# Attention with top-64 selection: staged threshold rounds, a pipeline one tile deeper, and loads in another order

## The chip, the cores and the metric

The program runs on one core of a Trainium2 chip. Its metric is the device time of one execution in microseconds (us). The core has a matmul engine (TensorE, PE in the rows), a vector engine (VectorE, DVE), an activation engine (ScalarE, ACT), GpSimd (POOL) and SyncE (SP), which here issues all the loads and stores (DMAs). The engines run side by side, each in its own fixed order, and wait for each other by semaphores.

## The reference

A transformer block on x of shape 4 x 2048 x 256: half a feed-forward part, attention, half a feed-forward part. In the attention each query keeps only the 64 keys whose index score is highest.

```python
qkv = x @ w_qkv.T + b_qkv                      # Q, K get a rotary embedding
iq = (x @ w_iq.T + b_iq).reshape(B, S, 4, 64)
ik = x @ w_ik.T + b_ik
iw = x @ w_iw.T + b_iw
head_scores = relu(einsum('bqhd,bkd->bhqk', iq, ik))
index_scores = einsum('bhqk,bqh->bqk', head_scores, iw)
_, top_idx = top_k(index_scores, 64)
logits = einsum('bqd,bkd->bqk', Q, K) / 16 + (0 where chosen, else -inf)
out = softmax(logits) @ V @ w_o.T + b_o
```

## The kernel before

The program has a setup, a first phase (feed-forward and all projections, `ffn_project_phase`), the attention phase (`attention_phase`) and a last feed-forward phase. Projections go to DRAM scratch and are loaded again by the attention. Numbers of full precision are kept as a high and a low part, so each product is three matmuls (`three`).

The attention phase works on 64 tiles of 128 queries, 16 tiles for each of 4 batches. For a tile i:

- TensorE makes index scores of 4 heads against 2048 keys in eight score units (`score_unit`, one head and half the keys each) into the two halves of the bank zp, in the order of `UNITS`. A unit needs the relu pass of the unit two before it. ScalarE takes relu (`relu`) and multiplies heads 2 and 1 by the query's head weights `iwp` (`weight`); GpSimd (`weigh`) sums heads 3, 2 and 1 into `u`; VectorE (`scores`) adds head 0 with `iwd`. The index queries `iq`, and the weights `iwp` and `iwd`, have one buffer each, so the next load waits until the last reader is done.
- VectorE finds the 64th score: it takes the best eight of each of 64 groups of 32 keys (`group_best`, 64 MAX8), which are stored rank by rank in `cand`; the best eight of ranks 4 to 8 (`best_of_later_ranks`) join ranks 1 to 3. Then eight rounds (`threshold_round`: MAX8, then MATCH_REPLACE of what was found) over these 200 elements give the 64th.
- ScalarE marks the keys left out (`left_out`) and counts the candidates (`count_candidates`). TensorE sums the counts over the queries (`check`); ScalarE turns the sum into a flag (`check_result`); VectorE reads it (`checked`) and, only where the count isn't exact, selects again over all 2048 scores (`select_again`).
- TensorE makes the logits in four quarters (`logits`, in turn into two banks lp), each masked by VectorE (`mask`, into `pr`). The row's negative maximum (`negative_maximum`) goes to ScalarE for the exponential (`exponentials`). Each quarter is transposed (`transposes`) into the one bank pt, copied by ScalarE (`high`, pTh), its rest taken by VectorE (`low`, pTl), and multiplied with V (`values`) into the one bank op. VectorE makes the result (`output`, x2t), from op, the inverse sum and x1t. x1t and x2t have one buffer each.

Every engine has a function `tile(i, ...)` in which its share for several tiles is interleaved by hand, and a loop over pairs of tiles. The work is spread over three such steps: in step i TensorE makes the score units of tile i+1, the last two quarters of the logits and all transposes and values of tile i-1, and the first two quarters of the logits of tile i. VectorE selects for tile i and masks tile i-1. SyncE's own `tile` fixes the order of the loads; each waits for the semaphore of the last reader, and what stands behind it in SyncE's queue waits too. The index keys `ik` (one buffer for 2048 keys), `kT` and `v` are loaded anew for each batch, kT and v in quarters.

Of the kernel before, what the change touches and what calls it, by code (L numbers as in the profile page):

```python
# [46 lines left out]
SURPLUS = float(P * (NCAND + 1 - 8 - 7))  # L47
# [23 lines left out]
def macaron_kernel(nc, d):  # L71
# [11 lines left out]
    with ExitStack() as outer:  # L83
# [12 lines left out]
        w.epsilon = sb(outer, nc, "epsilon", [P, RT])  # L96
        with ExitStack() as proj:
# [113 lines left out]
def ffn_project_phase(nc, d, w):  # L211
# [6 lines left out]
    with ExitStack() as ctx:  # L218
# [122 lines left out]
        def _(sp):  # L341
# [68 lines left out]

            def body(g, before=2, more=2):
# [20 lines left out]
            load_cs(NG - 1)  # L432
            store_projected(NG - 2)
# [767 lines left out]
def attention_phase(nc, d, w):  # L1201
# [4 lines left out]
    UNITS = [(3, 0), (2, 0), (1, 0), (3, 1), (2, 1), (1, 1), (0, 0), (0, 1)]  # L1206
    NU = len(UNITS)
    with ExitStack() as ctx:
# [11 lines left out]
        ik = buf("ik", [P, SEQ], FP32R)  # L1220
        iq = buf("iq", [P, 2, IH, P], FP32R)
        qT = buf("qT", [P, 2, 2, DC, P], FP32R)
        iwp = buf("iwp", [P, IH])
        iwd = buf("iwd", [P, IH])
# [5 lines left out]
        tie_i = buf("tie_i", [P, HALF], I32)  # L1230
# [5 lines left out]
        cnt = buf("cnt", [P, 1])  # L1236
        marks = buf("marks", [P, NCAND + 1], U8)
# [3 lines left out]
        dve_gate = buf("dve_gate", [1, NKN + 1])  # L1241
# [4 lines left out]
        rsum = buf("rsum_t", [P, 1])  # L1246
# [9 lines left out]
        ik_loaded = count("ik_loaded")  # L1256
        k_loaded = [count(f"k{n}_loaded") for n in range(NKN)]
        v_loaded = [count(f"v{n}_loaded") for n in range(NKN)]
        iq_loaded = count("iq_loaded")
        iwp_loaded = count("iwp_loaded")  # L1260
        iwd_loaded = count("iwd_loaded")
# [24 lines left out]
        pool_step = count("pool_step")  # L1286
        const_set = count("const_set")
# [3 lines left out]
        def _(sp):  # L1291
# [6 lines left out]
            def load_ik(b):  # L1298
                row = at(b * SEQ)
                if positive(b):  # L1300
                    sp.wait_ge(z_done, at(b * TB * NU))
                for part in range(2):
                    sp.dma_start(f32(ik[part * ID:(part + 1) * ID, :]),
                                 d.ik[part, :, bass.ds(row, SEQ)]).then_inc(ik_loaded, 16)
# [11 lines left out]
            def load_v(b):  # L1316
                for n in range(NKN):
# [47 lines left out]
            def tile(i, b, j, parity, started=2, more=2):  # L1365

                if j == 0 and started > 0:
                    load_k(b, (0, 1))
# [4 lines left out]
                if more > 0:  # L1373
                    load_iwd(i + 1)
                if more > 1:
                    if j == TB - 2:
                        load_ik(b + 1)
                    load_iq(i + 2)
# [6 lines left out]
                if j == 0 and started > 0:  # L1385
                    load_v(b)
# [494 lines left out]
```

## Time and profile before

| | |
|---|---|
| median of 3 runs | 2674.55 us (2671.84 to 2677.54) |
| profiled execution | 2676.97 us, span of its profile 2675.1 us |
| busy over the span | PE 2470.2, DVE 2117.2, ACT 1740.3, POOL 1380.0 us |
| attention phase | from about 736 to 2251 us |

Everything below is from the one profiled execution; the first number of a timeline row is its start in us from the start of the span, the second its length. In square brackets stands how long the engine had been idle and what released it. SPq rows are the DMA issues on SyncE's queue, and their length is the issue, not the transfer.

### The profile page before, as it was taken

Reading aid. Unit: us, or ns where it says so; the run is one execution under the profiler, and the core shown is the slowest. Engines: PE = TensorE matmul, PEld = TensorE weight load, DVE = VectorE, ACT = ScalarE, POOL = GpSimd, SP = SyncE. Lnnn points to the kernel's source line nnn. Section 1 sums busy time; section 2 is a strip of 40 time slices with the busy share of each in tenths; the row PEclk is TensorE's granted clock in tenths of the full one; section 3 lists DMA queues with packets and bytes.
Section 4 is the critical chain, followed back from the end, with each engine's and each line's share of the span. In section 5 each row is a group of like instructions: output and inputs, shape, how many; then the busy total and the mean of one; then the engine's idle time right before and its main releaser. Section 6 shows DMA issues by size and latency. Waiting matters only on the chain. (4 is left out here: it accounts for less than half of the span.)

```text
span 2675.1 us, 52310 instructions
## 1 busy us (share of the span) xinstructions
PE 2470.2 (92%) x14188; PEld 2046.9 (77%) x14188; DVE 2117.2 (79%) x8901; ACT 1740.3 (65%) x2193; POOL 1380.0 (52%) x1292
## 2 busy tenths in 40 slices
PE   4999999999649999999999999999999996999999
PEld 3788788887537887778888778887787874888888
DVE  4677877777438999889999899998999994666665
ACT  2445546455347888788888788887888882443433
POOL 0043232332467777777878687777877770000000
PEclk7999999999879999999999999999999998999999
DMA  3164655756751111251111421112411111112121
GB/s 96 56 177 129 177 152 151 188 135 172 197 175 45 47 47 47 52 172 47 47 47 47 152 83 47 47 47 70 159 49 48 47 40 34 56 63 65 60 63 48
DMA packets 231290, 239.60 MB, mean 90 GB/s; under 512 B 43856, under 2 KB 176976, under 8 KB 230736
## 3 DMA queue, kind: packets, MB, share of 16 engines
q1 hardware_dynamic: 231248, 239.10, 31.8%
q8 instruction: 19, 0.31, 0.0%
q14 instruction: 23, 0.19, 0.0%
HBM read 142.43 MB, written 96.60 MB: 89 GB/s over the span
## 5 line engine op out<-in xcount | busy, mean ns | idle before, releaser
L1542 ACT ACTIVATE relus<-zp 128x1024 f32<-128x1024 f32 x512 | 510.4, 1022 | 163.2 <-PE zp L1436 160.5
L1436 PE MATMUL zp<-ik,iq 128*128 128x512 f32 x2048 | 547.0, 405 | 73.3 <-DMA iq<-iq_scratch 68.1
L1436 PEld LDWEIGHTS zp<-ik,iq 128*128 128x128 f32 x2048 | 382.8, 192 | 160.0 <-issue 59.4
L1697 DVE MAX8 cand<-sc 128x8 f32<-128x32 f32 x4096 | 401.8, 191 | 0.0
L1650 POOL TENSOR_TENSOR u<-u,tie 128x512 f32<-128x512 f32 x256 | 327.3, 1300 | 10.7
L1658 POOL TENSOR_TENSOR u<-u,relus 128x512 f32<-128x512 f32 x256 | 328.7, 1307 | 1.1 <-ACT relus L1549 1.1
L1654 POOL TENSOR_TENSOR u<-u,relus 128x512 f32<-128x512 f32 x256 | 326.8, 1299 | 0.0
L1549 ACT ACTIVATE relus<-relus,iwp 128x1024 f32<-128x1024 f32 x256 | 295.2, 1153 | 21.4 <-DMA iwp<-iw_scratch 9.6
L1421 PE MATMUL op<-v,pTh 128*128 128x256 f32 x1024 | 304.3, 297 | 1.5 <-DVE pTl L1681 0.7
L1423 PE MATMUL op<-v,pTh 128*128 128x256 f32 x1024 | 286.1, 279 | 0.0
L1422 PE MATMUL op<-v,pTl 128*128 128x256 f32 x1024 | 285.9, 279 | 0.0
L1421 PE MATMUL lp<-kT,qT 128*128 128x512 f32 x512 | 220.5, 431 | 20.7 <-DVE mx L1752 17.3
L1689 DVE SCALAR_TENSOR_TENSOR sc<-relus,iwd,u 128x1024 f32<-128x1024 f32 x128 | 162.5, 1307 | 65.6 <-ACT relus L1542 46.1
L1752 DVE CUSTOM_DVE_ANT_0 pr<-lp,left 128x512 f32<-128x512 f32 x256 | 176.5, 690 | 47.0 <-issue 47.0
L1093 POOL TENSOR_TENSOR vec<-mvc,epsilon 128x4 f32<-128x4 f32 x16 | 4.5, 283 | 397.0 <-DVE mvc L1122 397.0
L1421 PEld LDWEIGHTS op<-v,pTh 128*128 128x128 f32 x1024 | 192.8, 188 | 17.2 <-DVE pTl L1681 12.6
L1556 ACT ACTIVATE pTh<-pt 128x512 fp32r<-128x512 f32 x256 | 152.0, 594 | 81.5 <-PE pt L1447 81.5
L1422 PE MATMUL lp<-kT,qT 128*128 128x512 f32 x512 | 203.5, 397 | 0.0
L1423 PE MATMUL lp<-kT,qT 128*128 128x512 f32 x512 | 202.7, 396 | 0.0
L1422 PEld LDWEIGHTS op<-v,pTl 128*128 128x128 f32 x1024 | 193.3, 189 | 2.7
L1423 PEld LDWEIGHTS op<-v,pTh 128*128 128x128 f32 x1024 | 192.7, 188 | 0.0
L1644 POOL TENSOR_TENSOR gate<-ones 128x1 f32<-128x1 f32 x128 | 26.1, 204 | 318.9 <-ACT relus L1542 283.2
(202 smaller groups left out, 6518.9 us busy)
## 6 DMA issues: line engine op xcount, KB each, us to landing
iq<-iq_scratch SPq DMA_DIRECT2D x128, 256.0 KB, 3.9
qT<-qT_scratch SPq DMA_DIRECT2D x64, 256.0 KB, 3.8
kT<-kT_scratch SPq DMA_DIRECT2D x64, 256.0 KB, 4.7
v<-v_scratch SPq DMA_DIRECT2D x32, 512.0 KB, 9.3
xaa<-in_x SPq DMA_DIRECT2D x16, 512.0 KB, 3.4
xra<-in_x SPq DMA_DIRECT2D x16, 512.0 KB, 6.2
csa<-in_cs_t SPq DMA_DIRECT2D x16, 512.0 KB, 6.2
x_scratch<-xoa SPq DMA_DIRECT2D x16, 512.0 KB, 5.4
```

What stands on the lines that cost most here:

```text
L1421: pe.matmul(to, lh, rh, start=start, stop=False)
L1422: pe.matmul(to, ll, rh, start=False, stop=False)
L1423: return pe.matmul(to, lh, rl, start=False, stop=stop)
L1436: ins = pe.matmul(zp[:, n % 2, k * KN:(k + 1) * KN], iq[:, part, head, :], ik[:, keys], start=(part == 0), stop=(part == 1))
L1542: act.activation(relus[:, head, keys], zp[:, n % 2, :], ACT.Relu).then_inc(relu_set, 1)
L1549: act.activation(relus[:, head, keys], relus[:, head, keys], ACT.Copy, scale=iwp[:, head:head + 1]).then_inc(weighted, 1)
L1650: pool.tensor_tensor(u[:, ks], u[:, ks], tie[:, k * KN:(k + 1) * KN], ALU.add).then_inc(pool_step, 1)
L1654: pool.tensor_tensor(u[:, ks], u[:, ks], relus[:, 2, ks], ALU.add).then_inc(pool_step, 1)
L1658: ins = pool.tensor_tensor(u[:, ks], u[:, ks], relus[:, 1, ks], ALU.add)
L1689: dve.scalar_tensor_tensor(sc[:, keys], relus[:, 0, keys], iwd[:, 0:1], u[:, keys], ALU.mult, ALU.add).then_inc(s_set, 1)
L1697: n = step(dve.max(ranks[:, g, :], quads[:, g // (BLOCK // GRP), g % (BLOCK // GRP), :, :]))
L1752: dve.tensor_tensor_reduce(out=pr[:, keys], in0=lp[:, n % 2, :], in1=left[:, keys], scale=SCALE, scalar=TAKEN, op0=ALU.subtract, op1=ALU.m ...
```

## The change

1. Threshold rounds. Rounds 0 to 2 look only through the 64 elements of rank 1, rounds 3 to 5 through the 128 of ranks 1 and 2, rounds 6 and 7 through all 200. The best eight of rounds 2, 5, 6 and 7 are kept in `tops`. The last of them is the threshold.
2. Check. The count is now the sum that the pass of the left-out marks gives along the way, and a pass over the 32 elements of `tops` shows whether any of them lies under the threshold. The check sums both with two tiny matmuls, and so waits for the marks (`left_set`).
3. Order. All engines' `tile` are written anew. In step i TensorE makes logits 2 and 3 and all transposes and values of tile i-2, logits 0 and 1 of tile i-1, and scores of tile i+1. The exponential of tile i-2 is in step i. There is one step more at the end.
4. Units run by halves of the keys: heads 3, 2, 1, 0 on the first half, then on the second. `ik` is loaded by halves, each with its own semaphore.
5. Loads. `iq`, `ik`, `iwp`, `iwd` and their semaphores belong to the program, not to the phase, and the first of each is loaded inside the phase before (`load_first_index`). In the first half of tile 0 VectorE does GpSimd's weighing. SyncE's order within a step is new, and `iwp` stands last in it.
6. GpSimd adds 1024 elements at a time, not 512.

The core of the diff (the order of VectorE and GpSimd's code is described or shown below):

```diff
-    UNITS = [(3, 0), (2, 0), (1, 0), (3, 1), (2, 1), (1, 1), (0, 0), (0, 1)]
+    UNITS = [(head, half) for half in range(2) for head in (3, 2, 1, 0)]
     NU = len(UNITS)
+    FIRST_RANK, FIRST_TWO, ALL_RANKS = (8, 8 + NGRP), (8, 8 + 2 * NGRP), (0, NCAND)
+    ROUND_RANKS = [FIRST_RANK] * 3 + [FIRST_TWO] * 3 + [ALL_RANKS] * 2
+    ROUND_TOPS = {2: 0, 5: 1, 6: 2, 7: 3}
...
-            def tile(i, b, j, parity, started=2, more=2):
-
-                if j == 0 and started > 0:
-                    load_k(b, (0, 1))
+            def tile(i, b, j, parity, started=2, more=2, first=False, last=False):
+
+                if more > 0:
+                    load_iwd(i + 1)
+                if j == TB - 2 and not last:
+                    load_ik(b + 1, 0)
+                if j == 1 and not first:
+                    load_v(b, (0, 1))
+                if more > 1:
+                    load_iq(i + 2)
+                if j == TB - 2 and not last:
+                    load_ik(b + 1, 1)
+                if j == 1 and not first:
+                    load_v(b, (2, 3))
+                if more > 0:
+                    load_q(i + 1, 1 - parity)
+                if j == 0 and first:
+                    load_v(b, range(NKN))
+                if j == 0 and not first:
+                    load_k(b, (2, 3))
+                if j == TB - 1 and not last:
+                    load_k(b + 1, (0, 1))
                 if started > 0:
                     load_x1(i - 1)
                 if started > 1:
                     store_x2(i - 2)
-                if more > 0:
-                    load_iwd(i + 1)
...
                 if more > 1:
                     load_iwp(i + 2)
...
+            def tile(i, parity):
+
+                if live(i - 2):
+                    logits(i - 2, parity, (2,))
+                    logits(i - 2, parity, (3,))
+                if live(i - 1):
+                    logits(i - 1, 1 - parity, (0,))
+                if live(i + 1):
                     score_unit(i + 1, 0)
                     score_unit(i + 1, 1)
...
+                if live(i - 2):
+                    transposes(i - 2, 0)
+                if live(i - 1):
+                    logits(i - 1, 1 - parity, (1,))
+                if live(i + 1):
                     score_unit(i + 1, 2)
...
+                if live(i - 2):
+                    transposes(i - 2, 1)
+                    values(i - 2, 0)
+                if live(i + 1):
                     score_unit(i + 1, 3)
+                if live(i - 2):
+                    transposes(i - 2, 2)
+                if live(i + 1):
                     score_unit(i + 1, 4)
...
+                if live(i - 2):
+                    values(i - 2, 1)
+                    transposes(i - 2, 3)
+                if live(i + 1):
                     score_unit(i + 1, 5)
...
+                if live(i - 2):
+                    values(i - 2, 2)
+                if live(i + 1):
                     score_unit(i + 1, 6)
+                if live(i - 1):
+                    check(i - 1)
+                if live(i - 2):
+                    values(i - 2, 3)
+                if live(i + 1):
                     score_unit(i + 1, 7)
```

The order of the queues is shown at three places, as the two programs have it.

SyncE, second step of its loop over pairs of tiles, before. The rows are, in turn, x1t, the store of x2t, iwd, iq, qT and iwp; the names in the brackets are the semaphores waited for (`att_x2_set`: the output is made).

```order
L1358 ISA [waits att_x2_set]
L1358 DMA x1t<-x1_scratch 128x256
L1363 DMA x2_scratch<-x2t 128x256 [waits att_x2_set]
L1344 DMA iwd<-iw_scratch 128x4 [waits att_s_set]
L1328 ISA
L1330 ISA [waits att_z_done]
L1330 DMA iq<-iq_scratch 64x2x512 x2
L1350 DMA qT<-qT_scratch 128x512 [waits att_l_done]
L1337 REGISTER_ALU
L1338 ISA [waits att_u_set]
L1338 DMA iwp<-iw_scratch 128x4
```

And in the changed program, the same step:

```order
L1372 DMA iwd<-iw_scratch 128x4 [waits att_s_set]
L1356 ISA
L1358 ISA [waits att_z_done]
L1358 DMA iq<-iq_scratch 64x2x512 x2
L1378 DMA qT<-qT_scratch 128x512 [waits att_l_done]
L1386 ISA [waits att_x2_set]
L1386 DMA x1t<-x1_scratch 128x256
L1391 DMA x2_scratch<-x2t 128x256 [waits att_x2_set]
L1365 REGISTER_ALU
L1366 ISA [waits att_u_set]
L1366 DMA iwp<-iw_scratch 128x4
```

iwd and iq moved ahead of the load of x1t and the store of x2t, and iwp is now directly behind these two; before, iwd, iq and qT stood between.

ScalarE, in the loop, before: the relu passes (zp), the first weight pass (relus<-relus,iwp, waiting for `att_iwp_loaded`), the exponential (pr).

```order
L1542 ACTIVATE relus<-zp 128x1024 [waits att_u_set]
L1536 REGISTER_ALU
L1542 ACTIVATE relus<-zp 128x1024 [waits att_u_set,att_z_done]
L1547 ISA
L1549 ACTIVATE relus<-relus,iwp 128x1024 [waits att_relu_set,att_iwp_loaded]
L1536 REGISTER_ALU
L1542 ACTIVATE relus<-zp 128x1024 [waits att_u_set,att_z_done]
L1549 ACTIVATE relus<-relus,iwp 128x1024 [waits att_relu_set]
L1560 ACTIVATE pr,rsum_t<-pr,nm 128x2048 [waits att_nm_set]
L1536 REGISTER_ALU
L1539 REGISTER_ALU [waits att_z_done]
L1542 ACTIVATE relus<-zp 128x1024 [waits att_u_set]
```

And in the changed program, from the first relu pass of the newest tile on, with the first two copies of transposed quarters (pTh):

```order
L1580 ACTIVATE relus<-zp 128x1024 [waits att_u_set]
L1591 REGISTER_ALU
L1593 REGISTER_ALU [waits att_pt_done]
L1594 ACTIVATE pTh<-pt 128x512 [waits att_o_done]
L1574 REGISTER_ALU
L1580 ACTIVATE relus<-zp 128x1024 [waits att_u_set,att_z_done]
L1585 ISA
L1587 ACTIVATE relus<-relus,iwp 128x1024 [waits att_relu_set,att_iwp_loaded]
L1591 REGISTER_ALU
L1594 ACTIVATE pTh<-pt 128x512 [waits att_o_done,att_pt_done]
L1574 REGISTER_ALU
```

The weight pass that waits for iwp now stands between the first and the second copy pTh of an older tile; before, it stood ahead of the exponential.

VectorE, in the loop, before, around the output (x2t):

```order
L1752 ISA pr,mx<-lp,left 128x512
L1752 ISA mx 128x1
L1786 MEMSET dve_gate 1x1 [waits att_s_set,att_cnt_set]
L1697 MAX cand<-sc 128x8 x7
L1766 REGISTER_ALU
L1769 ISA [waits att_o_done,att_x1_loaded]
L1771 SCALAR_TENSOR_TENSOR x2t<-op,rinv_t,x1t 128x256 [waits att_dve_step,att_x2_stored]
L1750 REGISTER_ALU
L1751 MEMSET dve_gate 1x1 [waits att_l_done]
L1752 ISA pr,mx<-lp,left 128x512
L1752 ISA mx 128x1
```

And in the changed program (pTl is the rest of a transposed quarter, L1755 and L1760 are the threshold rounds):

```order
L1755 MAX best<-cand 128x8 [waits att_dve_step]
L1760 MATCH_REPLACE cand<-best,cand 128x128 [waits att_dve_step]
L1755 MAX tops<-cand 128x8 [waits att_dve_step]
L1760 MATCH_REPLACE cand<-tops,cand 128x128 [waits att_dve_step]
L1719 REGISTER_ALU [waits att_pth_set]
L1720 TENSOR_TENSOR pTl<-pt,pTh 128x512 [waits att_o_done]
L1810 REGISTER_ALU
L1815 SCALAR_TENSOR_TENSOR x2t<-op,rinv_t,x1t 128x256 [waits att_x2_stored,att_dve_step,att_o_done,att_x1_loaded]
L1755 MAX tops<-cand 128x8 [waits att_dve_step]
L1760 MATCH_REPLACE cand<-tops,cand 128x200 [waits att_dve_step]
L1720 TENSOR_TENSOR pTl<-pt,pTh 128x512 [waits att_o_done,att_pth_set]
```

The output moved from between the first groups and the second mask to behind the rest of the first transposed quarter (pTl), which waits for `att_pth_set`, near the end of the rounds.

## Rows read from the trace of the kernel before

**Rows 1.** Busy time of each engine in a stretch of four tiles.

```profile
core 0: us, PE busy (x) PEld busy (x) DVE busy (x) ACT busy (x) POOL busy (x), PEclk, DMA share, GB/s
1640.00:1729.00 89.00, 87.20 (x491) 71.37 (x492) 82.90 (x441) 77.36 (x89) 70.90 (x65) 1.00 0.19 48
```

**Rows 2.** Timeline of VectorE, the last threshold search of two tiles.

```profile
908.64 0.37 DVE L1712 MAX8 best<-cand 128x8 f32<-128x200 f32 x1
...
930.82 0.37 DVE L1712 MAX8 best<-cand 128x8 f32<-128x200 f32 x1
```

**Rows 3.** Timeline of TensorE, first score matmuls of tiles 3 and 63.

```profile
818.26 2.10 PE L1436 MATMUL zp<-ik,iq 128*128 128x512 f32 x8 [0.15 <-issue]
...
2183.97 2.11 PE L1436 MATMUL zp<-ik,iq 128*128 128x512 f32 x8
```

**Rows 4.** Timeline, last score units of a tile, the iq loads, next first units.

```profile
1612.32 2.10 PE L1436 MATMUL zp<-ik,iq 128*128 128x512 f32 x8
...
1614.59 1.37 SPq L1330 DMA_DIRECT2D iq<-iq_scratch  x2
...
1619.97 2.10 PE L1436 MATMUL zp<-ik,iq 128*128 128x512 f32 x8 [0.49 <-DMA iq<-iq_scratch]
```

**Rows 5.** Timeline, an output and SyncE's DMAs behind it, and a weight pass.

```profile
914.36 0.47 DVE L1771 SCALAR_TENSOR_TENSOR x2t<-op,rinv_t,x1t 128x256 f32<-128x256 f32 x1
...
914.98 1.15 ACT L1549 ACTIVATE relus<-relus,iwp 128x1024 f32<-128x1024 f32 x1
915.02 0.33 SPq L1358 DMA_DIRECT2D x1t<-x_scratch  x1
...
916.22 0.33 SPq L1344 DMA_DIRECT2D iwd<-iw_scratch  x1
```

**Rows 6.** Timeline of one tile: logits, scores, transposes, their copies and rests, values.

```profile
917.62 0.50 PE L1421 MATMUL lp<-kT,qT 128*128 128x512 f32 x1
...
919.12 2.00 PE L1436 MATMUL zp<-ik,iq 128*128 128x512 f32 x8
...
923.95 0.66 PE L1447 MATMUL pt<-ident,pr 128*128 128x128 f32 x4
...
924.64 0.60 ACT L1556 ACTIVATE pTh<-pt 128x512 fp32r<-128x512 f32 x1 [0.27 <-PE pt L1447]
...
925.41 0.68 DVE L1681 TENSOR_TENSOR pTl<-pt,pTh 128x512 fp32r<-128x512 f32 x1
...
926.15 0.66 PE L1447 MATMUL pt<-ident,pr 128*128 128x128 f32 x4
926.56 2.10 PE L1436 MATMUL zp<-ik,iq 128*128 128x512 f32 x8
928.50 0.28 PE L1421 MATMUL op<-v,pTh 128*128 128x256 f32 x1
...
929.92 0.60 PE L1447 MATMUL pt<-ident,pr 128*128 128x128 f32 x4
```

**Rows 7.** Instructions that write cand or best: least, median, most ns.

```profile
L1714 DVE MAX8 best<-cand x448: 356/370/373, 776.0 to 2224.4; 128x8 f32<-128x200 f32 x150
...
L1703 DVE MAX8 cand<-cand x64: 494/495/498, 775.3 to 2217.0; 128x8 f32<-128x320 f32 x64
```

**Rows 8.** The line that loads iwp (L1338), from issue to landing.

```profile
DMA to landing us min/median/max: 1.5/2.1/7.3
```

**Rows 9.** Timeline, the start of the attention phase.

```profile
736.29 1.17 SPq L1303 DMA_DIRECT2D ik<-ik_scratch  x2
...
745.95 4.71 PE L1436 MATMUL zp<-ik,iq 128*128 128x512 f32 x12 [28.95 <-DMA iq<-iq_scratch]
```

**Rows 10.** Timeline of VectorE, the last output of the attention phase.

```profile
2250.26 0.48 DVE L1771 SCALAR_TENSOR_TENSOR x2t<-op,rinv_t,x1t 128x256 f32<-128x256 f32 x1 [1.77 <-PE op L1423]
```

**Rows 11.** Timeline of TensorE after a long and a shorter idle stretch.

```profile
1846.19 3.77 PE L1436 MATMUL zp<-ik,iq 128*128 128x512 f32 x8 [5.03 <-DMA iq<-iq_scratch]
...
2208.65 0.48 PE L1421 MATMUL lp<-kT,qT 128*128 128x512 f32 x1 [2.34 <-DVE mx L1752]
```

**Rows 12.** Busy time by stretch, columns as in rows 1, after the long idle.

```profile
1846.00:1851.00 5.00, 4.80 (x11) 3.80 (x12) 0.54 (x6) 2.02 (x2) 1.33 (x3) 0.50 0.15 44
```

More of the change, by code:

```diff
@@ L1477, in check @@
                 pe.wait_ge(cnt_set, i + 1)
+                pe.wait_ge(left_set, i + 1)
                 if not isinstance(i, int) or i > 0:
                     pe.wait_ge(ptl_set, i * NKN)
-                pe.matmul(pt[0:1, 0:1], cnt[:], ones[:], start=True, stop=True).then_inc(check_done, 1)
-            def tile(i, parity, first=False, more=2):
-                if not first:
-                    check(i - 1)
-                if more > 1:
+                pe.matmul(pt[0:1, 0:1], cnt[:, 0:1], ones[:], start=True, stop=False)
@@ L1487, in tile @@
+                pe.matmul(pt[0:1, 0:1], cnt[:, 1:2], heavy[:], start=False, stop=True).then_inc(check_done, 1)
+            def tile(i, parity):
[5 more added lines that the diff above has]
+                if live(i + 1):
                     score_unit(i + 1, 0)
                     score_unit(i + 1, 1)
-                if not first:
-                    logits(i - 1, 1 - parity, (2,))
@@ L1510, in tile @@
-                if more > 1:
-                    score_unit(i + 1, 6)
-                    score_unit(i + 1, 7)
-                if not first:
-                    values(i - 1, 1)
-                    transposes(i - 1, 3)
-                    values(i - 1, 2)
-                    values(i - 1, 3)
-            pe.wait_ge(const_set, 6)
-            for n in range(NU):
-                score_unit(0, n)
-            tile(0, 0, first=True)
+                if live(i - 2):
+                    values(i - 2, 1)
+                    transposes(i - 2, 3)
@@ L1523, in _ @@
             tile(1, 1)
-            with pe.Fori(1, NT // 2 - 1) as pair:
+            tile(2, 0)
+            tile(3, 1)
+            with pe.Fori(2, NT // 2 - 1) as pair:
                 tile(2 * pair, 0)
@@ L1527, in _ @@
             tile(NT - 2, 0)
[L1528 to L1529 removed]
+            tile(NT - 1, 1)
+            tile(NT, 0)
+            tile(NT + 1, 1)
         @block.scalar
@@ L1611, in _ @@
-            act.wait_ge(const_set, 6)
-            for n in range(NU):
-                relu(0, n)
-                head, half = UNITS[n]
-                if head in (1, 2):
-                    weight(0, head, half)
-            tile(0, 0, first=True)
+                if live(i + 1):
+                    relu(i + 1, 5)
+                    weight(i + 1, 2, 1)
+            act.wait_ge(const_set, 7)
+            tile(-1, 1)
+            tile(0, 0)
             tile(1, 1)
-            with act.Fori(1, NT // 2 - 1) as pair:
+            tile(2, 0)
@@ L1620, in _ @@
+            tile(3, 1)
+            with act.Fori(2, NT // 2 - 1) as pair:
                 tile(2 * pair, 0)
@@ L1826, in _ @@
[L1826 to L1831 removed]
+            tile(NT, 0)
+            tile(NT + 1, 1)
 _OUTS = [((BATCH, SEQ, D), "float32")]
```

371 lines of the change are left out of this document (196 added, 175 removed).

## The prediction

> **What bounds the kernel now.** I read the busy time of each engine by stretch first, then the distance between equal instructions of neighbouring tiles, then the timeline of one tile. The attention phase works through 64 query tiles of 128 queries. In an undisturbed stretch of four tiles TensorE is busy 87.2 of 89 us at the full granted clock, VectorE 82.9 and ScalarE 77.4 [rows 1]. The last threshold searches of tiles 5 and 6 start 22.18 us apart; over several such pairs I take 22.16 [rows 2]. TensorE is nearly full, and an edit gains only if it takes idle time from it. From the first score matmul of tile 3 (818.26) to that of tile 63 (2183.97) it is 1365.7 us [rows 3]; 60 periods are 1329.6, so 36 us are lost at the three changes of batch and on filling the pipeline. These and the late start are what respaced loads can win.
>
> Names: T0 to T3 are the transposes of a tile's four probability quarters (into the one bank pt), H their copies by ScalarE (pTh), R the rests by VectorE (pTl), V0 to V3 the value products, L0 to L3 the logits, S0 to S7 the eight score units of a newer tile. A T can start only when the R before it has emptied pt.
>
> **Single costs.** A MAX8 over 320 elements takes 495 ns, over 200 it takes 370 [rows 7]: 1.04 ns an element. Rounds 0 to 2 now look through 64 elements, 3 to 5 through 128, in place of 200: six instructions save 0.14 us each, six 0.07, 1.3 us a tile, and a copy goes. TensorE gets one more tiny matmul, about 0.1 us. ScalarE's pass over 201 elements becomes one over 32. GpSimd does the same elements in fewer instructions. VectorE, ScalarE and GpSimd were not the bound, so this alone brings nothing.
>
> **The order decides, so I walk through one period.** t = 0 is where S7 has been issued and L2 of the older tile can start. Passes without a row here are sized by their elements: masks (512) like R's 0.68, the exponential and the marks (2048) at twice ScalarE's weight pass less its fixed part, 2.1; scores (2 x 1024 on VectorE) 2.5.
>
> (1) S0 needs the next index queries, whose load waits for S7, as iq has one buffer. Before, V1, T3, V2, V3 and the check stood between S7 and S0; now L2, L3 and L0 do, about 4.2 us (an L takes 1.50 with its restart, 917.62 to 919.12 [rows 6]). In the trace the matmuls of S6 and S7 end at 1614.42, the load is issued at 1614.59 and S0 starts at 1619.97 after waiting 0.49 [rows 4]: 5.55 us. Other tiles waited less; I take 5.3 after t = 0. TensorE idles 1.1.
>
> (2) S0 and S1 take 1.94 (926.56 to 928.50 [rows 6]), so T0 is at 7.2. H starts 0.7 after T (923.95, 924.64 [rows 6]): H0 from 7.9 to 8.5, R0, 0.68 long [rows 6], until 9.2. VectorE is free for it: masks until 4.3, rounds 1 to 5 (0.59 x 2 + 0.72 x 3) and the search of later ranks, 0.5, until 8.4.
>
> (3) In the new order the output of the tile before (x2t) stands behind R0: 9.1 to 9.6. Before, it stood after the first 7 of 64 groups. SyncE now issues the weights' load (iwp) last in its tile, behind the load of x1t and the store of x2t, which wait for this very output. In the trace the output ends at 914.83, x1t is issued at 915.02 and the second DMA behind it at 916.22, 1.4 us later [rows 5]. A row of iwp needs 1.5, 2.1 or 7.3 us to land (least, median, most) [rows 8]; I take 2.0, so it is there at 13.0.
>
> (4) ScalarE needs that row for the weight pass after S1, which it could begin at 9.4. In its queue this pass stands ahead of H1. **ScalarE stands for 3.6 us on a load, and behind it H1, R1 and T2.** The pass takes 1.15 [rows 5]: H1 from 14.1 to 14.7, R1 until 15.4, T2 at 15.4. TensorE meanwhile has issued L1, S2, T1, V0 and S3, through at 12.6: it idles 2.8. Before, H0 to H3 stood behind weight passes as well, but SyncE did not put this load behind the output of the same period.
>
> (5) T2 takes 0.41, V 1.42 [rows 6], a single S 0.97: V1 ends at 18.2. VectorE ends round 7 at 15.7, makes the scores, then R2, until 18.75: T3 at 18.85, S5, V2 and S6 until 22.6. The marks, whose sum the check now needs, end at 22.5. Check 0.4, V3 1.5, S7 0.9: **25.4 us** a period, of which about 20.4 are TensorE's own work.
>
> Nothing covers it: the ring closes through S7 and its load to the next S0.
>
> On step (1): the trace shows 5.4 us from the issue of the pair of 256 KB loads to S0 [rows 4]. The Trainium skill, page "DMA: Bandwidth & Descriptors", section "Anatomy of one DMA", fits a DMA of its software path with 2.0 us plus bytes over 436 GB/s, by which an estimate for 256 KB is 2.6 us. With the second issue 0.7 us behind the first, S0 would then wait for nothing at 4.2, T0 for the exponential until 6.7, and the sum would be 60 x 0.5 = 30 us less. The trace disagrees for this transfer, and the sum here goes by the trace.
>
> **The sum.** (a) Start: the first score unit began at 745.95, after 28.95 us of idle; its loads were issued from 736.29 on [rows 9]. They now run inside the phase before, in SyncE's pause; scores start when GpSimd has set its constants, about 738.8. The queries of tile 1 no longer stand behind all keys and values, but 4 MB of values stand ahead of the weights of tile 2. With ScalarE's twelve passes of about 1.1 us a tile and these loads, S0 of tiles 1, 2 and 3 comes at about 751, 773 and 796: 22 less than 818.26 [rows 3]. (b) 60 periods of +3.24: +194. (c) Of the 36 us lost I leave 9, 3 a batch, for the 2 MB of keys or values that now stand ahead of x1t and iwp: -27. (d) End: from S0 of tile 63 (2183.97 [rows 3]) to the last output (2250.26 and its 0.48 [rows 10]) it was 66.8 us. The pipeline is now a tile deeper: 20.1 to S7's end, then two tiles without scores, bound by masks, exponential and the chain of T, H and R, 57 us: +10. Together +155. The profiled execution took 2676.97 (span 2675.1), so 2832; the median of the runs is 2.4 less: **2830**.
>
> **Rivals.** A is the above. Its period may be 24.6 to 26.3 (the row lands in 1.5, or each link costs a restart more; some 50 us either way), a batch change 0 to 8: 2770 to 2895.
>
> B, faster: the weights' row is there in time. That takes an output 3.6 us earlier than I place it, as if VectorE ran well ahead of TensorE. Then T2 comes at 12.6, T3 waits for R2 until 15.5, the check for the marks until 19.2, and the period is 21.9: start -26, periods 60 x -0.26 = -16, batches -27, end +8, together -61, 2613. The sign turns where the ring loses 2.6 of its 3.6 us, with the row there at 10.4. Against it: R0 itself ends only at 9.2, and no row of iwp landed under 1.5 us [rows 8]. For it: all my waits stand on orders, not on a trace.
>
> C, as A, but the granted clock falls in the gap before T2. After 5.03 us of idle eight matmuls took 3.77 in place of 2.10 us [rows 4, 11], at a granted clock of 0.50, that is 1.2 GHz [rows 12]; after 2.34 us of idle a matmul took its usual 0.48 [rows 11]. My gap is 2.8, nearer to the second. Half the clock for some 5 us adds 2.5 us of work to each tile, 0.6 of it covered by the wait for R2: +115, 2945.
>
> D, the change doesn't do what it says: the shorter searches miss a key and the full search of 2048 elements runs again. From the reference's scores for these inputs I worked out how many groups hold a key of the best 64: at least 31 in every one of 8192 rows, where 24 are needed; first and second ranks together at least 50, where 48 are needed; later ranks at most 7, where 8 fit. No row fails. Otherwise each tile would pay 16 passes of over 2 us on VectorE, some 2000 us in all.
>
> **Chances.** A 0.77, B 0.11, C 0.08, D 0.01, and 0.03 for a ring shortened to about the present time. The range 2745 to 2925 takes A with a margin on both sides for start and end, and leaves out B, D and most of C. Faster by over 0.2% (5 us, about what a measurement of this kernel can tell from no change) 0.12, within 0.02, slower 0.86.
>
> **What would show it.** In the new profile: thresholds 25 us apart; ScalarE's weight pass waiting for the DMA of iwp 3 to 4 us in nearly every tile; T2 waiting almost 3 us for R1 (pTl); S0 waiting 1 us for iq in every tile; the output behind R0. VectorE's share falls. I would be wrong if iwp landed before ScalarE asks for it, or if thresholds stood under 22 us apart.

## The result, and the profile after

| | before | after |
|---|---|---|
| median of the runs | 2674.93 us (2671.84 to 2677.54, 4 runs) | 2857.39 us (2854.72 to 2861.11, 4 runs) |
| ratio | | 1.0684, 95% interval 1.0665 to 1.0702 |
| span of the profile | 2675.1 us | 2859.1 us |

The change makes the kernel 6.8% slower. The page of the kernel after, its busy times and the groups with the waits in question:

```profile
PE 2490.0 (87%) x14316; PEld 2075.2 (73%) x14316; DVE 2007.0 (70%) x8841; ACT 1716.0 (60%) x2257; POOL 1380.6 (48%) x904
...
L1466 PE MATMUL zp<-ik,iq 128*128 128x512 f32 x2048 | 589.3, 417 | 106.4 <-DMA iq<-iq_scratch 71.6
...
L1587 ACT ACTIVATE relus<-relus,iwp 128x1024 f32<-128x1024 f32 x256 | 294.9, 1152 | 232.5 <-DMA iwp<-iw_scratch 226.1
...
L1477 PE MATMUL pt<-ident,pr 128*128 128x128 f32 x1024 | 165.9, 286 | 172.8 <-DVE pTl L1720 166.0
```

VectorE works 110 us less than before (2117.2), about 70 of it through the shorter rounds (the kernel before with these alone, `e6` below, has 2047.5). The program is 184 us longer all the same: no engine is the bound any more. The view of the waits, over the attention phase:

```profile
engine line waited for: us in total, times, longest us
POOL gate L1686 <- DVE sc L1728: 448.3, 61, 11.1
DVE pTl L1720 <- ACT pTh L1594: 348.5, 159, 7.4
ACT relus L1587 <- DMA iwp<-iw_scratch: 226.1, 62, 7.6
...
PE pt L1477 <- DVE pTl L1720: 164.5, 88, 5.7
...
PE zp L1466 <- DMA iq<-iq_scratch: 71.6, 63, 4.9
```

Read it from the end of the chain: TensorE waits for the rests pTl, VectorE for the copies pTh, ScalarE, which makes the copies, for the weights' row. 226.1 / 62 = 3.65 us a tile. The large wait of GpSimd (its row `gate`) reads as an effect and not a cause: it waits for VectorE's scores pass, which comes later as the whole tile does. In `e4` below, which leaves GpSimd's work as it is, this wait falls to 206.3 us.

The last threshold searches of neighbouring tiles, which answer to [rows 2] (now line 1753), in VectorE's timeline:

```profile
1302.34 0.36 DVE L1753 MAX8 tops<-cand 128x8 f32<-128x200 f32 x1
...
1328.67 0.36 DVE L1753 MAX8 tops<-cand 128x8 f32<-128x200 f32 x1
...
1353.84 0.36 DVE L1753 MAX8 tops<-cand 128x8 f32<-128x200 f32 x1
...
1380.08 0.36 DVE L1753 MAX8 tops<-cand 128x8 f32<-128x200 f32 x1
```

The distances are 26.33, 25.17 and 26.24: most neighbours alternate between 24.8 to 25.5 and 26.0 to 26.5. Over fourteen neighbours away from a batch change they make 25.66 on the mean, against 22.16 before. One tile in the timeline, S7 and the iq loads to S0 first (these answer to [rows 4]), then the output and SyncE's DMAs behind it (to [rows 5]), and the transposes:

```profile
1337.62 1.10 PE L1466 MATMUL zp<-ik,iq 128*128 128x512 f32 x4
...
1338.89 1.36 SPq L1358 DMA_DIRECT2D iq<-iq_scratch  x2
...
1344.05 2.09 PE L1466 MATMUL zp<-ik,iq 128*128 128x512 f32 x8 [1.22 <-DMA iq<-iq_scratch]
...
1345.98 0.60 PE L1477 MATMUL pt<-ident,pr 128*128 128x128 f32 x4
...
1346.54 2.40 POOL L1698 TENSOR_TENSOR u<-u,relus 128x1024 f32<-128x1024 f32 x1
...
1347.42 0.69 DVE L1720 TENSOR_TENSOR pTl<-pt,pTh 128x512 fp32r<-128x512 f32 x1 [1.46 <-ACT pTh L1594]
...
1348.03 0.48 DVE L1815 SCALAR_TENSOR_TENSOR x2t<-op,rinv_t,x1t 128x256 f32<-128x256 f32 x1
...
1348.70 0.33 SPq L1386 DMA_DIRECT2D x1t<-x_scratch  x1
...
1349.86 0.34 SPq L1366 DMA_DIRECT2D iwp<-iw_scratch  x1
...
1351.57 1.15 ACT L1587 ACTIVATE relus<-relus,iwp 128x1024 f32<-128x1024 f32 x1 [3.36 <-DMA iwp<-iw_scratch]
1352.63 0.58 ACT L1594 ACTIVATE pTh<-pt 128x512 fp32r<-128x512 f32 x1
...
1353.23 0.69 DVE L1720 TENSOR_TENSOR pTl<-pt,pTh 128x512 fp32r<-128x512 f32 x1 [3.99 <-ACT pTh L1594]
...
1353.98 0.66 PE L1477 MATMUL pt<-ident,pr 128*128 128x128 f32 x4 [2.31 <-DVE pTl L1720]
...
1354.39 1.74 PE L1466 MATMUL zp<-ik,iq 128*128 128x512 f32 x4
```

With t = 0 at 1338.54 (the end of what S7 issues) this is the prediction's chain: S0 at 5.5, T0 at 7.4, the output from 9.5, the weights' load issued at 11.3 and landed at 13.0, R1 done at 15.4 and T2 at 15.4. The last row is what the prediction gave only 0.08 to: the four score matmuls behind T2 take 1.74 us. In the tile before they follow an idle time of 2.37 us just as well and take 1.18 us, and the granted clock stays up there; S7 above takes 1.10. Busy time by stretch, the 5 us behind this T2 (columns as in [rows 1], to be read beside [rows 12]):

```profile
1354.00:1359.00 5.00, 5.00 (x25) 4.67 (x26) 5.00 (x26) 3.58 (x6) 3.45 (x3) 0.66 0.02 0
```

A mean granted clock of 0.66 is a part at the lower level of 1.2 GHz and a part at 2.4. Start and end of the phase in the timelines, to be read beside [rows 9], [rows 3] and [rows 10]:

```profile
735.83 1.65 PE L1466 MATMUL zp<-ik,iq 128*128 128x512 f32 x3 [21.12 <-POOL tie L1674]
...
798.96 0.73 PE L1466 MATMUL zp<-ik,iq 128*128 128x512 f32 x2 [0.31 <-DMA iq<-iq_scratch]
...
2356.94 0.74 PE L1466 MATMUL zp<-ik,iq 128*128 128x512 f32 x2 [0.84 <-DMA iq<-iq_scratch]
...
2432.86 0.48 DVE L1815 SCALAR_TENSOR_TENSOR x2t<-op,rinv_t,x1t 128x256 f32<-128x256 f32 x1 [1.81 <-PE op L1452]
```

The sum, term by term:

| term | predicted | measured |
|---|---|---|
| start (S0 of tile 3 against 818.26) | -22 | -19 (798.96) |
| 60 periods | +194 (60 x 3.24) | +209 (25.65 for 22.16) |
| batch changes and filling (36 before) | -27 (leaves 9) | -17 (1557.98 - 60 x 25.65 leaves 19) |
| end (66.8 before) | +10 | +10 (2433.34 - 2356.94 = 76.4) |
| last phase | 0 | +1 |
| together | +155 | +184 |

### The profile page after: what moved, and what is told of

Its sections match the earlier page's. It is cut to its first block and busy times, and to the rows that moved or that the text cites. A ratio compares the mean times of both kernels' runs of the same rounds, so it can differ in the third digit from the quotient of the medians.

```text
span 2859.1 us, 52037 instructions
## 1 busy us (share of the span) xinstructions
PE 2490.0 (87%) x14316; PEld 2075.2 (73%) x14316; DVE 2007.0 (70%) x8841; ACT 1716.0 (60%) x2257; POOL 1380.6 (48%) x904
## 5 line engine op out<-in xcount | busy, mean ns | idle before, releaser
L1466 PE MATMUL zp<-ik,iq 128*128 128x512 f32 x2048 | 589.3, 417 | 106.4 <-DMA iq<-iq_scratch 71.6
L1587 ACT ACTIVATE relus<-relus,iwp 128x1024 f32<-128x1024 f32 x256 | 294.9, 1152 | 232.5 <-DMA iwp<-iw_scratch 226.1
L1720 DVE TENSOR_TENSOR pTl<-pt,pTh 128x512 fp32r<-128x512 f32 x256 | 176.3, 689 | 356.9 <-ACT pTh L1594 356.7
L1450 PE MATMUL op<-v,pTh 128*128 128x256 f32 x1024 | 317.1, 310 | 0.1
L1477 PE MATMUL pt<-ident,pr 128*128 128x128 f32 x1024 | 165.9, 286 | 172.8 <-DVE pTl L1720 166.0
L1698 POOL TENSOR_TENSOR u<-u,relus 128x1024 f32<-128x1024 f32 x127 | 305.5, 2405 | 18.2
L1693 POOL TENSOR_TENSOR u<-u,relus 128x1024 f32<-128x1024 f32 x127 | 303.7, 2392 | 18.2
L1686 POOL TENSOR_TENSOR gate<-ones 128x1 f32<-128x1 f32 x127 | 84.6, 666 | 468.5 <-DVE sc L1728 448.3
L1690 POOL TENSOR_TENSOR u<-u,tie 128x1024 f32<-128x1024 f32 x127 | 304.3, 2396 | 10.6
L1452 PE MATMUL op<-v,pTh 128*128 128x256 f32 x1024 | 302.7, 296 | 0.0
L1477 PEld LDWEIGHTS pt<-ident,pr 128*128 128x128 f32 x1024 | 123.9, 145 | 224.1 <-DVE pTl L1720 199.9
L1450 PEld LDWEIGHTS op<-v,pTh 128*128 128x128 f32 x1024 | 211.1, 206 | 9.2 <-issue 0.3
L1452 PEld LDWEIGHTS op<-v,pTh 128*128 128x128 f32 x1024 | 209.9, 205 | 0.0
L1450 PE MATMUL lp<-kT,qT 128*128 128x512 f32 x512 | 207.5, 405 | 1.0 <-DVE mx L1796 0.8
L1452 PE MATMUL lp<-kT,qT 128*128 128x512 f32 x512 | 200.6, 392 | 0.0
L1451 PE MATMUL lp<-kT,qT 128*128 128x512 f32 x512 | 200.5, 392 | 0.0
```

The lines of the kernel that those rows point to most:

```text
L1450: pe.matmul(to, lh, rh, start=start, stop=False)
L1451: pe.matmul(to, ll, rh, start=False, stop=False)
L1452: return pe.matmul(to, lh, rl, start=False, stop=stop)
L1466: ins = pe.matmul(zp[:, n % 2, k * KN:(k + 1) * KN], iq[:, part, head, :], ik[:, keys], start=(part == 0), stop=(part == 1))
L1477: ins = pe.transpose(pt[:, k * P:(k + 1) * P], pr[:, keys], w.ident[:])
L1587: act.activation(relus[:, head, keys], relus[:, head, keys], ACT.Copy, scale=iwp[:, head:head + 1]).then_inc(weighted, 1)
```

## The experiments

All ratios are to the kernel before, whose median was 2675.81, 2674.19, 2674.32 and 2674.24 us in the four groups of runs.

### The loads' order: where the 3.6 us of the weights' row come from

`e1_weights_ahead` puts the weights' load ahead of x1t and x2t:

```diff
+                if more > 1:
+                    load_iwp(i + 2)
                 if started > 0:
...
                     store_x2(i - 2)
-                if more > 1:
-                    load_iwp(i + 2)
```

> The changed kernel, with one move in SyncE's step: the load of iwp stands ahead of the load of x1t and the store of x2t. It then waits only for GpSimd's sum u of the tile before. Theory 1 (the row of iwp comes late, and T2 stands behind it): the wait of the weight pass shrinks, but not to nothing, for in the changed kernel's trace GpSimd ends u at 1348.94, 10.4 us after S7, only 0.9 us before iwp was issued (1349.86). A ring through GpSimd then sets the pace: 18.6 of GpSimd from one half of the scores, 2.3 for the load, 1.1 + 0.6 + 0.7 for the weight pass, H1 and R1, 0.3 + 1.3 for round 7 and the next scores: 24.9 us a period in place of 25.7, so about 2810. Theory 2 (only the place in SyncE's queue is at fault): 21.9 a period, about 2640. Theory 3 (the wait for iwp only fills time that T2 would wait anyway, for R1 by VectorE's own order): no change, 2857.

`e2_output_early` leaves SyncE's order and moves the output ahead of R0 again:

```diff
                     inverse = inverse_sum(i - 2, parity)
+                    output(i - 2, inverse)
...
-                if live(i - 2):
-                    output(i - 2, inverse)
```

> The changed kernel, with VectorE's output (x2t) moved from behind R0 to right behind the inverse sum, before round 2. SyncE's order is kept. Theory 1: x1t and x2t are issued some 3 us earlier, but iwp waits for u as well, so the same ring through GpSimd as in the run with the load moved, about 24.9 a period and 2810; both runs should lie within 10 us of each other. Theory 2 (the output's place alone): 21.9 a period, 2640. Theory 3: 2857.

Measured: 2787.41 us, ratio 1.0417 (1.0399 to 1.0434), and 2791.47 us, 1.043 (1.0411 to 1.0449). Two different edits give the same 66 to 70 us, so both take the same link out of the ring. They give more than the 47 expected, and neither takes the wait away. A good half of it is the chain: away from a batch change the thresholds come 24.3 us apart, where they are 25.0 apart with the clock kept up (`e8` below). The rest comes through TensorE's clock, which is granted at 0.99 and 1.00 in the stretch from 1230 to 1480 us, against 0.97 in the kernel after, with T2 now waiting 1.7 us in place of 2.4. `e8` itself stands at 2825, 32 us under the kernel after. The timelines show what holds the load now. In e1, GpSimd's last pass over the older row, then the load, and the weight pass:

```profile
1346.35 2.40 POOL L1698 TENSOR_TENSOR u<-u,relus 128x1024 f32<-128x1024 f32 x1
...
1349.03 0.33 SPq L1366 DMA_DIRECT2D iwp<-iw_scratch  x1
...
1350.57 1.15 ACT L1587 ACTIVATE relus<-relus,iwp 128x1024 f32<-128x1024 f32 x1 [2.75 <-DMA iwp<-iw_scratch]
```

and in e2, where the output is done 5 us before:

```profile
1344.61 0.48 DVE L1815 SCALAR_TENSOR_TENSOR x2t<-op,rinv_t,x1t 128x256 f32<-128x256 f32 x1
...
1347.64 2.41 POOL L1698 TENSOR_TENSOR u<-u,relus 128x1024 f32<-128x1024 f32 x1
...
1350.21 0.34 SPq L1366 DMA_DIRECT2D iwp<-iw_scratch  x1
```

The load waits until GpSimd's sum `u` is complete (semaphore `u_set`) and goes out 0.2 to 0.3 us later. In the kernel after, GpSimd is done at 1348.94, only 0.9 us before the load. So behind the output stands a second link that is nearly as late. The thresholds are 24.27 to 24.45 apart in nearly all tiles of e1.

### Two rows, two sets of queries: the buffers

`e4_two_weights` gives `iwp` two buffers and issues the load of a tile right behind that of iwd:

```diff
-        w.iwp = sb(outer, nc, "iwp", [P, IH])
+        w.iwp = sb(outer, nc, "iwp", [P, 2, IH])
...
-                if positive(i):
-                    sp.wait_ge(u_set, at(i * 2))
+                if not isinstance(i, int) or i > 1:
+                    sp.wait_ge(u_set, at((i - 1) * 2))
...
                     load_iwd(i + 1)
+                if more > 1:
+                    load_iwp(i + 2, parity)
```

> The changed kernel with two buffers for iwp, one for even and one for odd tiles, and its load issued right behind that of iwd, two tiles ahead. It waits for u of two tiles before, so the row is there long before the weight pass. Theory 1: the ring without this wait is the one I worked out as 21.9 us a period (22.5 with what the first estimate missed), so 60 x 3.2 to 3.8 less: 2630 to 2665. Theory 3: T2 still waits for R1 by VectorE's order, 2857. Theory 4 (GpSimd's 18.6 us a tile and its wait for the scores set a period of 24 or more): 2760.

`e5_two_queries_too` is e4 with two buffers for `iq` as well:

```diff
-        ik, iq = w.ik, w.iq
+        ik, iq = w.ik, (w.iq, buf("iq1", [P, 2, IH, P], FP32R))
...
-                if positive(i):
-                    sp.wait_ge(z_done, at(i * NU))
+                if not isinstance(i, int) or i > 1:
+                    sp.wait_ge(z_done, at((i - 1) * NU))
```

> The run with two buffers for iwp, and two for iq as well: the index queries are loaded a tile earlier and no longer wait for S7. In that run S0 still waited 0.9 to 1.1 us for iq in every tile (51.6 us in 56 tiles between 900 and 2200), and the exponential ended just under T0's start. Theory 1 (my step 1: S0 stands on this load): S0 starts at 4.2 after t = 0, T0 follows the exponential, 0.9 to 1.0 less a tile, 60 x 0.95 = 57 less: about 2555. Rival (another ring, VectorE's masks and the exponential, takes over at once): 2600 to 2613.

`e5b_two_queries_only` has that second edit alone:

> The changed kernel with two buffers for iq and still one row buffer iwp, so that the wait of S0 goes and the wait for the weights' row stays. If the prediction's walk is right, S0 starts right behind L0 but T0 waits for the exponential (6.7 instead of 7.2 after t = 0), and the ring through R0, the output, x1t, x2t and iwp stays: each period loses 0.5 us, 60 x 0.5 = 30 us, 2827, thresholds 25.1 apart. Rival 1: S0's whole wait of 1.2 us comes back, since the score units that are issued earlier also serve the exponentials of the next tile: 57 to 70 us, 2787 to 2800. Rival 2: the two waits are in series in one ring only in part and the weights' row alone sets the period: nothing, 2855 to 2860.

| | median us | ratio (95%) | less than after |
|---|---|---|---|
| e4, two iwp | 2612.69 | 0.9771 (0.9753 to 0.9788) | 244.7 |
| e5b, two iq | 2794.16 | 1.0444 (1.0426 to 1.0461) | 63.2 |
| e5, both | 2554.61 | 0.9552 (0.9539 to 0.9565) | 302.8 |

The late weights' row is the whole loss, and more: with it in time the change is 2.3% faster than the kernel before. e4 changes two things for this, the second buffer and the load's place in SyncE's queue; the second buffer without the new place wasn't tried. It came out 17 us under the range expected for it. Part of the 244.7 us comes through the clock, which is 1.00 once the gap is gone; e8 prices that at some 32 us. This is rival B's condition, made by hand, and its sum said 2613. In the waits of e4 over the phase no wait for iwp is left, T2 hardly waits, and S0's wait for iq stays:

```profile
PE zp L1467 <- DMA iq<-iq_scratch: 63.0, 62, 4.7
...
PE pt L1478 <- DVE pTl L1723: 4.6, 3, 2.0
```

The two gains nearly add up (244.7 + 63.2 = 307.9 against 302.8), as links of one ring would. e5b came out in the range of its first rival: 63 us, not 30. S0 no longer waits, T0 stands at 1344.56, 6.1 after t = 0 and not 7.4, the output comes 1.3 us earlier, and then it is again GpSimd that holds the load:

```profile
1344.56 0.66 PE L1478 MATMUL pt<-ident,pr 128*128 128x128 f32 x4
...
1346.51 2.39 POOL L1699 TENSOR_TENSOR u<-u,relus 128x1024 f32<-128x1024 f32 x1
...
1349.06 0.34 SPq L1367 DMA_DIRECT2D iwp<-iw_scratch  x1
```

Its shortest thresholds are 24.27 apart, as in e1 and e2: three edits at three places have one floor. e5b doesn't stay on it: in somewhat under half of its tiles they are 24.7 to 25.1 apart, and its granted clock from 1230 to 1480 us is 0.97, as in the kernel after.

The stretches of e5 and of e9 (below), to be read beside [rows 1]; first e5:

```profile
1230.00:1480.00 250.00, 249.50 (x1482) 210.35 (x1481) 224.14 (x1298) 224.24 (x275) 213.62 (x120) 1.00 0.29 88
```

and e9, with VectorE at 233 of 250 us:

```profile
1230.00:1480.00 250.00, 247.68 (x1448) 205.49 (x1447) 232.95 (x1295) 220.55 (x270) 211.99 (x119) 1.00 0.29 87
```

TensorE is busy 249.5 of 250 us at the full clock, and the thresholds are 20.93 apart. This version beats both kernels.

### What the gap does to the clock

`e8_filler` keeps every wait and lets TensorE do twelve useless matmuls in the gap, into columns of the op bank that nobody reads:

```diff
+                    for _ in range(12):
+                        pe.matmul(op[:, D:2 * D], w.w1h[:, 0, 0:P], w.w1h[:, 0, 0:2 * P], start=False, stop=False)
                     transposes(i - 2, 2)
```

> The changed kernel, with twelve additional matmuls of 256 columns between S3 and T2, 1.4 us of TensorE, into columns of op that nobody reads. They stand where TensorE waits 2.3 to 2.5 us for R1, so they delay nothing. In the changed kernel every second tile shows matmuls at half pace behind this wait (S4 in 1.74 in place of 1.18 us; periods of 26.3 and 24.9 in turn, granted clock 0.97). Theory (the idle stretch lets the granted clock fall, and that costs 1.1 to 1.4 us in every second tile): periods all near 25.0, clock 1.00, 60 x 0.6 less: about 2820. Rival (the two periods come from something else, for instance the pair of loop bodies): 2857, or above it.

Measured: 2825.09 us, 1.0562 (1.0546 to 1.0578). More work, 32 us less time. The timeline: the filler, T2 and the score matmuls behind it at their full pace; then the stretch as a whole.

```profile
1341.36 1.60 PE L1537 MATMUL op<-w1h 128*128 128x256 f32 x12
1343.81 0.66 PE L1477 MATMUL pt<-ident,pr 128*128 128x128 f32 x4 [0.86 <-DVE pTl L1722]
1344.22 1.18 PE L1466 MATMUL zp<-ik,iq 128*128 128x512 f32 x4
```

```profile
1230.00:1480.00 250.00, 228.45 (x1360) 191.61 (x1360) 187.94 (x1089) 188.12 (x231) 178.94 (x101) 1.00 0.15 42
```

In the kernel after the same stretch reads:

```profile
1230.00:1480.00 250.00, 217.27 (x1217) 179.89 (x1215) 184.15 (x1078) 182.25 (x223) 176.76 (x98) 0.97 0.16 42
```

The periods of e8 are 24.6 to 25.3, without the alternation. Over eleven neighbours away from a batch change they make 25.0 on the mean. So about 25.0 is the period of the chain of waits, and some 0.65 of the 25.65 is the clock: 60 x 0.65 = 39 us. From S0 of tile 3 to S0 of tile 63 the profile of e8 is 39.9 us shorter (1518.1 for 1558.0); 6 us of it are lost behind that, and the medians differ by 32.

### The threshold rounds by themselves

`e3_all_ranks` is the kernel after with its first six rounds over all ranks; `e9_all_ranks_two_buffers` has the same edit on e5, and `e11_filler_all_ranks` has it on e8:

```diff
-    FIRST_RANK, FIRST_TWO, ALL_RANKS = (8, 8 + NGRP), (8, 8 + 2 * NGRP), (0, NCAND)
+    FIRST_RANK, FIRST_TWO, ALL_RANKS = (8, NCAND), (8, NCAND), (0, NCAND)
```

> The changed kernel, with the first six rounds over the 192 elements of ranks 1 to 3 in place of 64 and 128; order, check and loads are kept. It adds 6 x 0.13 + 6 x 0.065 = 1.2 us of VectorE a tile. Theory 1 (VectorE is not the bound): in the changed kernel VectorE waits 1.46 us for H0 before R0, which hides five of the six rounds' share; nothing or up to 0.2 us a tile, 2855 to 2870. Rival (VectorE's time is on the ring): 60 x 1.2 = 72 more, 2930.

> The version with two buffers for iq and two for iwp (2554.6), with the first six rounds over all 192 elements instead of 64 and 128: 1.2 us more of VectorE in each tile, 75 us in all. Theory: on the short period of 20.9 us VectorE (about 19 us of it) is near the bound; R0 stands behind the rounds and would end about 1 us later, T1, V0 and T2 behind it; the score units in between hide part. 0.4 to 1.0 us a period: 2580 to 2615. Rival 1: TensorE alone bounds this version and the staged rounds are worth nothing there either: 2553 to 2560. Rival 2: VectorE is the bound: all 1.2 us, 2625 or more.

> The changed kernel with the twelve filler matmuls ahead of T2 (2825.1 without the next edit) and with the first six rounds over all 192 elements instead of 64 and 128, 1.2 us more of VectorE a tile. Without the filler that second edit made the changed kernel 9.5 us shorter (2857.4 to 2847.9), and in its profile fewer of the four score matmuls behind T2 ran below their usual pace. Theory (the granted clock explains it): with the filler the clock stays up in either case, so the longer rounds have nothing to win: 2823 to 2840, thresholds 24.9 to 25.2 apart. Rival (it is a gain of the order, such as a shorter wait of T2 after later rounds): the 9.5 us come here as well, 2812 to 2818.

`e6_rounds_in_before` puts the staged rounds alone into the kernel before:

```diff
+                among = cand[:, 8:8 + NGRP] if r < 3 else cand[:, 8:8 + 2 * NGRP] if r < 6 else cand[:, 0:NCAND]
...
-                    dve.max(best[:], cand[:, 0:NCAND]).then_inc(thr_set, 1)
+                    dve.max(best[:], among).then_inc(thr_set, 1)
```

> The kernel before with only the rounds changed: rounds 0 to 2 over the 64 elements of rank 1, 3 to 5 over 128, the rest over 200; its order, check and loads are kept. Theory 1: TensorE is the bound, so 1.2 us less of VectorE a tile is worth little, nothing to 0.2 us a tile (the threshold comes earlier, and the check and the marks that follow it with it): 2660 to 2676. Rival (VectorE's chain of the threshold, marks and first mask is on the ring of the kernel before): 60 x 1.2 = 72 less, 2604.

| kernel | rounds over all ranks | staged rounds | staging is worth |
|---|---|---|---|
| before | about 2674.2 | 2664.68 (e6), ratio 0.996 (0.9946 to 0.9974) | -10 |
| after | 2847.90 (e3), 1.064 (1.062 to 1.0661) | 2857.39, 1.0684 (1.0665 to 1.0702) | +9 |
| after with filler | 2831.62 (e11), 1.0585 (1.0568 to 1.0603) | 2825.09 (e8), 1.0562 (1.0546 to 1.0578) | -7, intervals overlap |
| after with two buffers each (e5) | 2578.82 (e9), 0.9645 (0.9629 to 0.9662) | 2554.61 (e5), 0.9552 (0.9539 to 0.9565) | -24 |

The same 1.2 us of VectorE a tile is worth anything from a loss to 24 us. With two buffers each the long rounds cost 0.4 us a tile (thresholds 21.33 apart in e9, 20.93 in e5; 60 x 0.4 = 24, at the low end of what was expected). Between 826 and 2050 us TensorE waits ahead of T0 for the exponential in 38 tiles of e9, 7.1 us in all, and once in e5: the masks that the exponential needs stand in VectorE's fuller queue. That this is the whole of the 24 us isn't shown. The gain of e3, which none of its expectations had, is gone once the filler holds the clock, as expected of the clock. In the profiles the four score matmuls behind T2 ran at their usual pace (up to 1.25 us) in 33 of 63 tiles of the kernel after, in 39 of e3, and in 57 of e8 and of e11. Why longer rounds keep the clock up more often isn't settled: the median idle time ahead of T2 is 2.36 us after and 2.26 in e3, a small difference.

### What of the change can be had in the old order

`e7_first_loads_in_before` moves the first ik, iq, iwp and iwd loads of the kernel before into the phase before, and iq of tile 1 ahead of half the keys and of v:

```diff
             load_cs(NG - 1)
+            load_first_index()
...
-            load_k(0, range(NKN))
-            load_v(0)
+            load_k(0, (0, 1))
             load_iq(1)
+            load_k(0, (2, 3))
             load_iwp(1)
+            load_v(0)
```

> The kernel before with only its start changed: the first ik, iq, iwp and iwd are loaded inside the phase before, and the queries of tile 1 stand ahead of half of the keys and of all values. Theory 1: the first score unit starts 7 us earlier (738.8 in place of 745.95), and S0 of tile 1 near 755 in place of 772; from tile 3 on 15 to 22 us earlier: 2652 to 2660. Rival (the depth of the pipeline, not the loads, sets the start): under 7 less, 2668 or more.

Measured: 2666.35 us, 0.9972 (0.9962 to 0.9983). The early start is there, as the timeline shows beside [rows 9] and [rows 3]:

```profile
736.38 6.12 PE L1447 MATMUL zp<-ik,iq 128*128 128x512 f32 x16 [21.10 <-POOL tie L1643]
...
803.85 2.08 PE L1447 MATMUL zp<-ik,iq 128*128 128x512 f32 x8 [0.19 <-issue]
```

Tile 3 starts 14.4 us earlier than in [rows 3] (818.26), and only 8 us arrive at the end, between the two expectations. Between the two profiled executions 10.6 us arrive: 1.8 us are lost from tile 3 to tile 63, and 2.1 in the last phase. The other 3 us lie in how single executions differ from their median.

`e10_parts_in_before` has e6, e7 and two buffers for iq in the old order:

```diff
-            load_iq(0)
...
+        ik, iq = w.ik, (w.iq, buf("iq1", [P, 2, IH, P], FP32R))
...
+                    load_iq(i + 2, parity)
...
-                    load_iq(i + 2)
```

> The kernel before, in its own order, with three parts: the staged rounds, the first index loads in the phase before, and two buffers for iq (one for iwp, loaded as before). It lacks only the deeper order and the units by halves. The two parts alone measured -10 and -8 us; the wait for iq in the old order (31 us of TensorE's idle time) may go too. Theory: the deeper order is worth something once its loads come in time, so this stays above 2554.6: 2625 to 2655. Rival: the gain of the two-buffer version is the buffers' alone and the order is worth nothing: 2550 to 2570.

Measured: 2633.96 us, 0.9844 (0.9827 to 0.986). Two thirds of the gain of e5 is therefore not to be had without what e10 lacks: 2634.0 - 2554.6 = 79 us. It lacks the deeper order and the units by halves, and also the second row buffer, the new check and GpSimd's longer passes. The row buffer would find little to win there, as ScalarE waits for iwp only once in e10, 6.1 us; the others weren't tried by themselves. In thresholds it is 22.08 apart against 20.93, 60 x 1.15 = 69; and a batch change costs 3.5 to 5 us in e10, 0.6 to 1.4 in e5 (about 10 in the kernel before), some 11 us for the three.

## Why the prediction came out as it did

**Forecast 2830, measured 2857; the direction and the cause held, the size was 27 us short.** By its own steps:

- Step (1), S0 waits for iq: 5.3 and an idle time of 1.1 predicted, 5.5 and 1.22 in the trace. The prediction had gone by the trace of before here, and that held. The landing of iq, from the view of the line that loads it (L1358):

```profile
DMA to landing us min/median/max: 3.5/3.9/4.5
```

The estimate of 2.6 us, worked out from the fit for the software path in the Trainium skill (page "DMA: Bandwidth & Descriptors", section "Anatomy of one DMA"), by which S0 would wait for nothing, doesn't hold for this pair of loads, which SyncE issues. The price that the prediction set on this wait, 30 us, was too low: taking it away gave 63 (e5b).
- Steps (2) and (3), T0 and the output: 7.2 and 9.1 predicted, 7.4 and 9.5 measured. The row was there at 13.0, as predicted, by way of a later issue (11.3) and a shorter landing, 1.8 us at the median where 2.0 was taken.
- Step (4), ScalarE stands 3.6 us for the row: 3.65 on the mean, 3.36 in the tile shown, T2 at 15.4 in both. TensorE idles 2.3 to 2.4, not 2.8. e4 shows that this step is the cause: without the wait 245 us go, some 32 of them through the clock that the gap lowers.
- Step (5), the period: 25.4 predicted. Undisturbed by the clock it is 25.0 (e8): T3 waits 0.25 where 0.6 was set. **The mean is 25.65, since in about every second tile the granted clock fell.** This is the term that was mis-sized, 60 x 0.25 = 15 us, and it hides two errors of opposite sign: the walk 0.4 too long, and 0.65 for the clock not in it. Rival C, which priced the fall at 115 us and gave it 0.08, was half right: it happens, in half the tiles, and e8 prices it at 32 us.
- Term (c), the batch changes: 9 us left, 19 measured, 10 us wrong. It was a guess of 3 us a batch; thresholds at the three batch changes are 27.9 and 27.9, 29.7 and 27.4, and 28.3 and 26.7 apart in the kernel after. Once iwp has its second buffer a change of batch costs next to nothing (no more than 0.2 us in e4, 0.6 to 1.4 in e5). Term (a) was 3 us too good, term (d) right.
- "This alone brings nothing" of the shorter rounds was wrong by 10 us in the kernel before (e6): thresholds are 22.02 apart there, not 22.16, and TensorE's idle time over the span is 197 us, not 205.
- Rival B had the right price (2613; e4 gave 2612.7), in part by luck, and the wrong condition. Of its terms the start (-26) and the end (+8) hold in e4 within 1 us; the 60 periods gave -11 and not -16, the batch changes -35 and not -27. An output 3.6 us earlier would not have been enough, as e2 shows: the load also waits for GpSimd's last pass over the row it overwrites, done at 10.4 after t = 0. The prediction followed one of the two waits of that load and not the other.
- Rival D didn't happen: no pass of the full search over 2048 elements stands in the attention phase of the kernel after.

## What to carry to other kernels

A load into a single buffer has as its earliest issue the last of all its readers and whatever stands ahead of it in its queue; work out both before an order is written, since taking one away only brings up the other (e1, e2 and e5b have one floor, thresholds 24.3 us apart). A small transfer, here 2 KB a tile, can cost more than any engine's work if its wait stands ahead of other work in an in-order queue; a second buffer of that size, with the load issued earlier, turned a loss of 6.8% into a gain of 2.3%, and a second buffer for the queries too made it 4.5%. An order should be judged only with its loads in time: the one tested here looked worse than the old one and is then 79 us better than the old one with most of the same parts.

## What was not expected of the hardware

- Idle times of 2.2 to 2.5 us ahead of T2 lowered TensorE's granted clock in about every second tile (30 of 63) and left it alone in the others, with the same work in both. In the kernel before, an idle time of 2.34 us had left the pace as it was [rows 11]. Twelve matmuls of no use, 1.6 us, in that gap ended nearly all of it and saved 32 us.
- A one-element operation of GpSimd, the gate ahead of `u`, takes 0.19 us at one time and 1.17 at another; the long one below stands beside VectorE's scores pass, 2.46 us over two operand tensors:

```profile
1340.10 0.19 POOL L1686 TENSOR_TENSOR gate<-ones 128x1 f32<-128x1 f32 x1
...
1354.12 2.46 DVE L1728 SCALAR_TENSOR_TENSOR sc<-relus,iwd,u 128x1024 f32<-128x1024 f32 x2
...
1355.47 1.17 POOL L1686 TENSOR_TENSOR gate<-ones 128x1 f32<-128x1 f32 x1 [6.53 <-DVE sc L1728]
```

Whether VectorE is the reason wasn't tried.
- MAX8 over 64 elements takes 0.21 us, over 128 it takes 0.29, over 200 it takes 0.36 and over 320 it takes 0.48: by an estimate from these four, short searches keep a fixed part of about 0.14 us.
